# Edge convolutions of a graph network: table stores by groups, turn 0's one-hots spread over TensorE's pass, gathers without a wait for TensorE

**Profile.** The page is one execution under the profiler, slowest core; times in us unless marked ns, Lnnn a source line. Parts: engine busy times, 40 slices in busy tenths (PEclk is TensorE's granted clock), DMA queues, the critical chain, the costliest instruction groups (busy, mean ns, idle before and its releaser), DMA issues. The chain is left out here.

```text
span 2314.1 us, 59737 instructions
## 1 busy us (share of the span) xinstructions
PE 1978.0 (85%) x23672; PEld 1883.6 (81%) x23672; DVE 1702.0 (74%) x4726; ACT 939.5 (41%) x1397; POOL 1310.5 (57%) x1025
## 2 busy tenths in 40 slices
PE   5294549999999999999979758989999968999981
PEld 4142228999999999999979758989999958999981
DVE  8997997555555555555654569979898867988886
ACT  0295550000000000000013355659989717989953
POOL 0380008877777778777600014437777764777774
PEclk9996558999999999999989879989999978999995
DMA  3397002223223222232200048924545424454532
GB/s 144 97 385 300 1 1 26 23 23 33 23 23 33 23 23 23 23 33 23 23 15 2 1 166 298 344 84 147 159 142 162 136 81 118 147 167 135 164 110 70
DMA packets 150685, 227.46 MB, mean 98 GB/s; under 512 B 87665, under 2 KB 109841, under 8 KB 147122
## 3 DMA queue, kind: packets, MB, share of 16 engines
q1 hardware_dynamic: 68786, 186.03, 22.5%
q0 software_dynamic: 74688, 28.51, 12.6%
q10 hardware_dynamic: 6976, 9.75, 1.4%
HBM read 123.37 MB, written 100.84 MB: 97 GB/s over the span
## 5 line engine op out<-in xcount | busy, mean ns | idle before, releaser
L656 PE MATMUL ps<-parts,at 128*128 128x192 f16 x11250 | 946.2, 247 | 20.5 <-DVE parts L755 10.5
L656 PEld LDWEIGHTS ps<-parts,at 128*128 128x128 f16 x11250 | 937.5, 98 | 23.7 <-issue 19.3
L698 POOL DMA_INDIRECT weight_matrix<-w,place x392 | 611.6, 1560 | 174.0 <-issue 95.9
L1868 PE MATMUL ps<-yparts,source_onehots_c 128*128 128x192 f16 x7000 | 614.5, 248 | 6.5 <-DVE source_onehots_c L1736 6.5
L1630 POOL DMA_INDIRECT messages_c<-y_table,srci_sb x504 | 497.6, 987 | 207.3 <-issue 145.1
L1868 PEld LDWEIGHTS ps<-yparts,source_onehots_c 128*128 128x128 f16 x7000 | 581.6, 99 | 8.6 <-DVE source_onehots_c L1736 7.0
L726 ACT ACTIVATE ea_limbs<-ea_in,ea_scale 128x392 f16<-128x392 f32 x32 | 19.9, 621 | 740.1 <-DMA ea_in<-in_eaT 732.0
L784 DVE SCALAR_TENSOR_TENSOR t<-ps,coef,g 128x96 f32<-128x96 f32 x400 | 127.2, 318 | 246.6 <-PE ps L656 243.3
L1736 DVE TENSOR_SCALAR source_onehots_c<-sources_spread,shift 128x1280 f16<-128x1280 f16 x512 | 286.1, 568 | 0.1
L1658 ACT ACTIVATE source_gaps_c<-sources_spread,unshift 128x1280 f16<-128x1280 f16 x188 | 255.8, 1361 | 32.2 <-DVE source_onehots_c L1736 16.7
L1795 DVE SCALAR_TENSOR_TENSOR messages_c<-messages_c,brk 128x96 f32<-128x96 f32 x784 | 251.6, 321 | 17.3
(11 more groups left out here) (390 smaller groups left out, 1861.1 us busy)
## 6 DMA issues: line engine op xcount, KB each, us to landing
weight_matrix<-blank SPq DMA_DIRECT2D x27, 1600.0 KB, 20.1
weights<-weight_matrix SPq DMA_DIRECT2D x25, 1728.0 KB, 8.7
run_max<-messages_c SPq DMA_DIRECT2D x28, 960.0 KB, 4.7
ea_c<-edge_limbs SPq DMA_DIRECT2D x28, 896.0 KB
edge_limbs<-ea_limbs SPq DMA_DIRECT2D x128, 98.0 KB
run_max<-messages_c SPq DMA_DIRECT2D x28, 384.0 KB
sources_spread<-sources_by_tile ACTq DMA_DIRECT2D x26, 320.0 KB, 3.3
messages_c<-y_table,srci_sb POOLq DMA_INDIRECT x504
```

Source lines behind the costliest of these rows:

```text
L656: mm = nc.tensor.matmul(m.ps[:, bank, 0:2 * D], m.at[:, s, blk * P:(blk + 1) * P], parts[:, s, :], start=(s == 0), stop=(s == NB - 1))
L698: nc.gpsimd.indirect_dma_start(cells, bass.IndirectOffsetOnAxis(m.place[:, t:t + 1], 0), m.w[:, t:t + 1], None, compute_op=ALU.add).then_i ...
L1868: return nc.tensor.matmul(m.ps[:, i // 2, at:at + 2 * D], hot[:, b, i * P:(i + 1) * P], parts[:, b, :], start=(b == 0 and i % 2 == 0), sto ...
```

**Timings so far.**

| what | us |
|---|---|
| median of 3 runs | 2323.02 |
| the profiled execution's own time | 2316.15 |
| its span in the trace | 2314.1 |
| last copy of the table of convolution 0 ends | at 1533.24 |
| convolution 0's gathers, first to last start | 1547.12 to 1871.54 |
| convolution 1's gathers, first to last start | 1934.68 to 2258.82 |
| ScalarE's one-hot: gap (L1658) and Relu (L1661), mean | 1.361 and 1.270 |
| busy, of the span: TensorE, VectorE, ScalarE, GpSimd | 85%, 74%, 41%, 57% |

**Computes.**

```python
def _egnn_conv(x, src, dst, edge_attr, W_msg, W_edge, W_root, b):
    msg = x[src] @ W_msg + edge_attr @ W_edge
    agg = jax.ops.segment_max(msg, dst, num_segments=x.shape[0])
    agg = jnp.where(jnp.isneginf(agg), 0.0, agg)
    return agg + x @ W_root + b

c1 = jax.nn.leaky_relu(_egnn_conv(X, src, dst, edge_attr, W1_msg, W1_edge, W1_root, b1))
c2 = jax.nn.leaky_relu(_egnn_conv(c1, src, dst, edge_attr, W2_msg, W2_edge, W2_root, b2))
x = _layernorm(x + c2, axis=-1)
```

**Change tried.** The table of each convolution is stored by its 7 groups, each as soon as it is copied, by SyncE in the stage in which it is made; the loads of the edge attributes for a convolution's first two turns move too (`load_attributes`, with tiles that live through both convolutions). VectorE makes turn 0's one-hots at most 6 blocks ahead of TensorE's pass and puts the first ten of turn 1 between them (`FIRST_MADE`); the scaling of the edge weights comes behind all of these. ScalarE's load of turn 2's sources waits for the last of turn 0's. The gathers' wait on `used` goes.

```diff
+MADE_AHEAD = 6
+def first_made():
+    order, later = [], [b for b in BY_DVE if b < SPLIT_B]
+    for b in DVE_FIRST:
+        order.append((0, b))
+        if b >= MADE_AHEAD and b % 2 == 0:
+            order.append((1, later.pop(0)))
+    return order + [(1, b) for b in later]
+FIRST_MADE = first_made()
...
                 sp.dma_start(m.srcb[:, k, :, :], of.unsqueeze(0).to_broadcast([P, PICKS, P])).then_inc(m.srcl[0][k], 16)
+            load_attributes(sp, m, d, 0)
+            store_table(sp, m, d, table, 0)
...
+def load_attributes(sp, m, d, k):
+    turn, odd = k % TN, k % 2
+    limbs = d.eas.rearrange("l q t e -> (l q) t e")
+    sp.dma_start(m.ea[odd][:], limbs[:, turn * TURN:(turn + 1) * TURN, :]).then_inc(m.eal[odd], 16)
+
+def store_table(sp, m, d, q, layer):
+    rows = d.yt.rearrange("(i p) f -> p i f", p=P)
+    for g, (a, n) in enumerate(GROUPS):
+        sp.wait_ge(q.yc, g + 1)
+        sp.dma_start(rows[:, a:a + n, :], m.ytab[:, a:a + n, :]).then_inc(m.table_stored[layer], 16)
...
-            load_ea(0)
-            load_ea(1)
-            sp.dma_start(d.yt.rearrange("(i p) f -> p i f", p=P), m.ytab[:]).then_inc(yst, 16)
+            if layer == 0:
+                load_attributes(sp, m, d, 1)
             for k in range(TN):
                 sp.wait_ge(ran, TURN * k + STORES[1][0] + 1)
                 store_run(k, 0)
-                if k + 2 < TN:
+                if k + 2 < TN or layer == 0:
                     sp.wait_ge(terms, NEG * k + NEG)
-                    load_ea(k + 2)
+                    load_attributes(sp, m, d, k + 2)
...
-            sp.wait_ge(yst, 16)
+            if layer == 0:
+                store_table(sp, m, d, q, 1)
...
-            g.wait_ge(yst, 16)
+            g.wait_ge(yst, 16 * NG)
...
-                        if j > PICKS or k >= 1:
-                            g.wait_ge(used, NB * k + (j - PICKS) * NB // (TURN - PICKS))
...
-            a_.wait_ge(hotv, len(DVE_FIRST))
+            a_.wait_ge(hotv, FIRST_MADE.index((0, DVE_FIRST[-1])) + 1)
             load_sources(2)
             onehots(1, low)
             take_rows(0)
...
                     if k >= 1:
                         v.wait_ge(used, NB * (k - 1) + b + 1)
+                    elif b >= MADE_AHEAD:
+                        v.wait_ge(used, b - MADE_AHEAD + 1)
...
-            onehots(0, DVE_FIRST)
+            for k, b in FIRST_MADE:
+                onehots(k, [b])
             do(nc.vector.tensor_scalar(wrest[:], m.we[:, layer, :], scl, m.unes[:], ALU.mult, ALU.mult))
...
-            onehots(1, low)
             v.wait_ge(seeded, 1)
```

More of the change, by code:

```diff
@@ L1542, in edge_conv @@
         parts, scl, un = m.yparts, m.scl[:, layer:layer + 1], m.un[:, layer:layer + 1]
-        ea = sb("ea", [LIMBS * DE, 2, TURN, P], F16)
         wl, wrest = sb("w_limbs", [LIMBS * DE, D], F16), sb("w_rest", [LIMBS * DE, D], F32)
@@ L1553, in edge_conv @@
         wscaled = sem("edge_weights_scaled")
-        yst, eal = sem("y_stored"), [sem("ea_a"), sem("ea_b")]
+        yst, eal, loads = m.table_stored[layer], m.eal, TN // 2 * layer
         got = [[sem(f"rows_{side}_{g}_gathered") for g in range(NEG)] for side in "ab"]
@@ L1583, in _ @@
             rdram = d.run.rearrange("(p t) f -> p t f", t=T)
-            limbs = d.eas.rearrange("l q t e -> (l q) t e")
-            def load_ea(k):
-                sp.dma_start(ea[:, k % 2, :, :], limbs[:, k * TURN:(k + 1) * TURN, :]).then_inc(eal[k % 2], 16)
             def store_run(k, h):
@@ L1739, in _ @@
             nc.vector.memset(msg[:, 1, TURN - 1, :], -BIG).then_inc(seeded, 1)
-            onehots(0, DVE_FIRST)
+            low = [b for b in BY_DVE if b < SPLIT_B]
+            high = [b for b in BY_DVE if b >= SPLIT_B]
+            for k, b in FIRST_MADE:
+                onehots(k, [b])
             do(nc.vector.tensor_scalar(wrest[:], m.we[:, layer, :], scl, m.unes[:], ALU.mult, ALU.mult))
@@ L1747, in _ @@
             do(nc.vector.tensor_scalar(some[:], m.some[:], un, None, ALU.mult))
-            low = [b for b in BY_DVE if b < SPLIT_B]
-            high = [b for b in BY_DVE if b >= SPLIT_B]
-            onehots(1, low)
             v.wait_ge(seeded, 1)
@@ L1858, in onehot_made @@
                 elif first:
-                    pe.wait_ge(hotv, DVE_FIRST.index(b) + 1)
+                    pe.wait_ge(hotv, FIRST_MADE.index((0, b)) + 1)
                 elif b in BY_ACT:
@@ L1886, in pick_by_bank @@
                     pe.wait_ge(wscaled, 1)
-                pe.wait_ge(eal[odd], 16 * half + 16)
+                pe.wait_ge(eal[odd], 16 * half + 16 + 16 * loads)
                 for bank in range(PBANKS):
@@ L1895, in pick_by_bank @@
                         at = 2 * D * (i % 2)
-                        mm = nc.tensor.matmul(m.ps[:, bank, at:at + D], ea[:, odd, i, :], wl[:], start=False,
+                        mm = nc.tensor.matmul(m.ps[:, bank, at:at + D], m.ea[odd][:, i, :], wl[:], start=False,
                                               stop=(i % 2 == 1), skip_group_check=True)
@@ L1908, in edge_terms @@
                 for j in range(n):
-                    mm = nc.tensor.matmul(m.ps[:, PBANKS + e % EBANKS, j * D:(j + 1) * D], ea[:, odd, a + j, :], wl[:],
+                    mm = nc.tensor.matmul(m.ps[:, PBANKS + e % EBANKS, j * D:(j + 1) * D], m.ea[odd][:, a + j, :], wl[:],
                                           start=True, stop=True)
@@ L2042, in program @@
             m.high = c.enter_context(nc.semaphore("strip_high"))
+            m.table_stored = [c.enter_context(nc.semaphore(f"table_of_conv_{layer}_stored")) for layer in range(2)]
+            m.eal = [c.enter_context(nc.semaphore(f"edge_attributes_{s}_loaded")) for s in "ab"]
             m.srcb = late("sources_spread", [P, 2, PICKS, P], F16)
+            m.ea = [late("edge_attributes_a", [LIMBS * DE, TURN, P], F16)]
             kept = end[0] - begin
@@ L2067, in program @@
         weighted_sum(nc, m, d)
+        m.ea.append(sb("edge_attributes_b", [LIMBS * DE, TURN, P], F16))
         edge_conv(nc, m, d, 0, out)
```

**Outcome.** The kernel now needs 0.53% less time.

The changed kernel takes 2308.09 us (median of 4 runs, 2307.08 to 2311.88) against 2323.07 us before (2320.85 to 2323.17): 15.0 us between the medians. The ratio of the runs is 0.9947, 95% interval 0.9933 to 0.996, which is 9 to 16 us. The profiled execution of the changed kernel took 2311.88 us, the longest of its four, and that of the kernel before 2316.15 us, less than all its timed runs. So the two traces lie only 4.0 us apart in span, and the size of the gain is read from the times; the traces tell where it was won and where it was given back.

The account below looks back on a forecast made before the run. GpSimd's gathers were taken to pace both edge convolutions. An 11.6 us earlier first gather, less 3 us, and TensorE's 2 us plus VectorE's 6 us put each convolution's end 8 to 9 us earlier, twice 17 us: 2306 us, range 2298 to 2313.

Parts of the forecast that it names:

- The gathers set the pace, and the first starts 11.6 us earlier: Edge convolutions: GpSimd's 252 gathers fill 324 us; with stores by groups the first starts near 1535.5 instead of 1547.12.
- The estimate of 2 us for a store to land: Start of a convolution: the last table copy ends at 1533.24, and its store lands an estimated 2 us later.
- The removed wait for TensorE's place is worth little by itself, as the gathers are the slower side: Gathers in the edge convolutions: dropping their wait for TensorE's place gains little by itself; no size was given.
- The spread one-hots put ScalarE's copies near 1564 and TensorE's turn 1 some 6 us late: Turn 0: its last one-hot comes near 1555.5, ScalarE's copies move from 1556.81 to near 1564, TensorE's turn 1 some 6 us later.
- Turn 2's gathers give back 3 us to the stores of turn 0's maxima: Turn 2: gathers running ahead meet the stores of turn 0's running maxima, giving back an estimated 3 us once per convolution.
- TensorE's chain ends about 2 us earlier: Each convolution: TensorE gets 8.2 us of waits back against turn 1's 6 us delay, ending about 2 us earlier.
- the last turn's VectorE work loses about 6 us of waits for gathers: Last turn of a convolution: VectorE waits about 6 us less for gathered rows.
- the forecast's 8 to 9 us per convolution: End of each convolution: both chains, TensorE's and the gathers', put it some 8 to 9 us earlier.
- The rival, one-hots made just in time costing TensorE 0.57 us each (2343 us): Turn 0: 12.5 us over 22 one-hots plus 6 less 8.2; each convolution 10 us later; chance of slower 0.03.

**Why the prediction was right in its size, and which steps of it missed.**

The forecast was 2306 us (2298 to 2313) for a measured 2308.09 us, and faster. The main cause of the gain is that the gathers start earlier and no longer wait for TensorE's place, the two together. With the table stored by groups and that wait taken away, but turn 0's one-hots made at once as before, the kernel took 2308.32 us (0.9944 of before), as much as the whole change gave (0.9947). The stores by groups alone gave 0.9975, the removed wait alone 1.0003, nothing. With the table stored in one piece again, ahead of the attribute loads, the first gather came 7.9 instead of 0.6 us after the start of the convolution (12.3 before), and 0.9977 was left.

**The gathers set the pace, and the first starts 11.6 us earlier: right for the kernel before.** The first gather of convolution 0 moved from 12.3 to 0.6 us after VectorE's first instruction there. The estimate of 2 us for a store to land held: the last two groups landed 2.1 and 1.8 us after their issue. VectorE's waits for gathered rows in convolution 0 fell from 31.5 to 14.7 us, and TensorE's waits for VectorE between turns from 8.2 to 1.4 us. After the change, by VectorE's waits, the gathers set the pace in the last two turns alone: from the first to the last of a convolution's 252 gathers it is now some 332 us, 23.7 us a turn, and VectorE's first additions of the turns 2 to 11 of convolution 0 start 21.8 us apart, so the lead melts from turn to turn.

**The removed wait for TensorE's place is worth little by itself, as the gathers are the slower side: right as said, but its worth beside the early start was left out, and that is over half of the gain.** In the trace before, the gathers start late and run behind TensorE, and no gather waits over 0.31 us for its place. Once they start early, the same wait binds: the second gather of a convolution waited 3.3 and 4.0 us for TensorE, and then took 5.7 and 5.4 us beside VectorE's run of 22 one-hots, where a gather takes 0.94 us undisturbed. With the stores by groups in place, taking the wait away is worth 8 us (2316.45 to 2308.32 us), and 16 us between the medians where the one-hots are spread as well (2324.5 to 2308.09 us): TensorE's turn 1 is then late, and three waits of gathers for it came to 9.7 us in convolution 0. So the forecast's 11.6 us of earlier start had a condition that it did not name.

**The spread one-hots put ScalarE's copies near 1564 and TensorE's turn 1 some 6 us late: right in the trace, but no cost that the times show.** The copies came at 1565.89, and TensorE's turn 1 started 7.45 us later than before, of which 0.85 us is the later start of the convolution. But the change without the spread took 2308.32 us, the same within the intervals of some 4 us. A term that was missing is on the other side: with one-hots made in one run, the gathers beside them took 1.49 to 2.47 us, so turn 0's gathers took 27.3 us against 24.5 us with the spread in convolution 0 (in convolution 1 there was no such difference, 24.5 and 24.7 us). Putting the copies ahead of ScalarE's one-hots gained nothing (2312.98 us); VectorE then waited 7.54 us for the copies one turn later.

On gathers beside VectorE the Trainium skill has a rule: in "SBUF — State Buffer", section "SBUF: two separate sides", it says that while VectorE runs an instruction in a 2-port mode, GpSimd is locked out of a port that the two share and cannot write the descriptors of a DMA that it issues. The two gathers of 5.7 and 5.4 us, which ended 0.8 us behind VectorE's runs, are in line with it, though no run here shows the port itself; the gathers of 1.49 to 2.47 us beside another such run show that gathers also get through while a run of many short instructions goes on.

**Turn 2's gathers give back 3 us to the stores of turn 0's maxima: right, once.** 2.9 us in convolution 0; in convolution 1 there were two such waits, 5.0 us together.

**TensorE's chain ends about 2 us earlier, and the last turn's VectorE work loses about 6 us of waits for gathers: the second failed.** Counted from the first instruction of the convolution, TensorE's last one-hot matmuls ended 5.0 us earlier in convolution 0 and 1.0 us in convolution 1. But in the last turn VectorE waited 0.22 + 1.88 + 2.50 + 1.35 = 5.95 us for rows before and 0.60 + 2.52 + 4.16 = 7.28 us after in convolution 0, and 5.32 and 4.12 us in convolution 1. The gathers lost their lead on the way. In the two traces, convolution 0 starts its gathers 11.8 us earlier, and gives back 2.9 us in the wait for stores, 4.4 us in longer gathers and 2.9 us at the last rows, whose landing comes later where the moved attribute load is issued just behind them: 1.6 us are left of it (from the first instruction to the first gather of the maxima, which follows the last turn, 345.5 to 344.0 us). Convolution 1 starts them 11.4 us earlier and keeps 2.2 us (344.9 to 342.8).

These two traces lie only 4.0 us apart, where the medians lie 15.0 us apart. The pair that differs in the stores and the moved loads alone (the gathers free and the one-hots made at once in both), with executions near their medians, shows 348.5 to 342.7 and 346.1 to 336.4 us, 15.5 us together, which is the size of the forecast's 8 to 9 us per convolution. There too it did not come from the last turn, in which VectorE waited 5.9 and 6.4 us in convolution 0 and 5.3 and 4.5 us in convolution 1, but from TensorE's chain, whose last one-hot matmuls ended 9.1 and 8.4 us earlier. So the forecast's sum met the time with a term of 6 us per convolution that did not come, which is luck in part; how the changed kernel itself, with TensorE's turn 1 late, comes to the same time as the kernel without the spread, no trace of it shows.

**The rival, one-hots made just in time costing TensorE 0.57 us each (2343 us): did not happen.** TensorE's first 220 matmuls of convolution 0 took 21.1 us with the one-hots spread, and 226 of them 21.2 us before; only the scaling of the edge weights, which now comes behind the one-hots, held it there, 2.1 us.

What stays open: whether the spread costs or brings 2 or 3 us, which the intervals do not tell. Moving the attribute load away from the last gathers of convolution 0 was not tried by itself, so its 2.9 us are read from the rows alone.

**What to carry to other kernels.**

A wait that costs nothing in a profile is costless only at the order of work which that profile shows; when a change lets an engine start earlier, look again at every wait in front of it, as the second one may take back what the first one gave. Here an 11 us earlier start in each of two convolutions was worth 6 us in all with the old wait in place and 14 us without it. Where a stage needs a whole table in DRAM, store it in pieces as it is made, with nothing large ahead of it in the queue, and look at what the loads that moved now run beside.

**What the runs showed of the hardware.**

A gather issued by GpSimd took 0.94 us undisturbed, and 1.49 to 2.47 us beside an unbroken run of 22 of VectorE's one-hots, in convolution 0 of the kernel with stores by groups and free gathers. In convolution 1 of the same kernel, beside the same run, the gathers took 1.10 to 1.24 us; an attribute load had been issued just before in the first case and not in the second, but the runs do not separate that from other causes. Where a gather first waited for TensorE and started in the middle of such a run, it took 5.7 and 5.4 us, until 0.8 us after the run's end, with that load and without it.

Where a load of 896 KB by SyncE was issued 0.15 to 0.26 us behind the last gather, VectorE's addition started 7.0 to 7.3 us after that gather, in convolution 0 of all six kernels that have it there (7.06 us in the changed kernel). Where there is none it was 4.0 to 4.3 us, in convolution 1 of all eight kernels and in convolution 0 of the kernel before and of the one that only lacks the gathers' wait:

```profile
1875.86 1.01 POOL L1628 DMA_INDIRECT messages_c<-y_table,srci_sb  x1 [0.30 <-DVE messages_c L1793]
...
1880.05 0.46 DVE L1762 TENSOR_TENSOR messages_c<-messages_c,ps 128x288 f32<-128x288 f32 x1 [1.37 <-DMA messages_c<-y_table,srci_sb]
```
